# Half of the next image's values moved into layer 1, a new order of work behind the attention, and 16 row maxima moved out of it

## The edit

One of the two halves of the next image's values (24 products) leaves the start of the feed-forward part and goes behind the row maxima of layer 1, partly ahead of the transpose of the maxima and partly behind it. Of the 64 row maxima of the next image's group 0, 42 instead of 58 stay in the attention steps; 22 instead of 6 go among the feed-forward jobs, in five places. The projection, mean and transpose jobs there change places, on TensorE, VectorE and ScalarE alike. In layer 1 f and g are evacuated by halves, so that the first row maxima can be computed when half of f and g is there; four of the 16 maxima go ahead of the rest. The four reciprocals of the previous image's layer 1 move from steps 0 and 1 to steps 1 and 2.

```diff
     NEXT = ("vals0", "vals1", "q1", "k1")
-    LOOP_JOBS = (["vals0", "vals1"] + [f"up0_{j}" for j in range(4)] + ["down0"]
-                 + [f"up1_{j}" for j in range(4)] + ["down1", "f", "g", "q1", "h", "k1"])
+    LOOP_JOBS = (["vals0"] + [f"up0_{j}" for j in range(4)] + ["down0"]
+                 + [f"up1_{j}" for j in range(4)] + ["down1", "f", "g", "q1", "h", "k1", "vals1"])
     PAIR = {name: i % 3 for i, name in enumerate(LOOP_JOBS)}
+    PAIR["vals1"] = PAIR["q1"]
     NJ = len(LOOP_JOBS)
...
-    SPREAD = {1: (4, 4, 4, 5, 4, 4, 4, 4, 4, 4, 4, 5, 5, 5, 4, 0), 0: (0, 0, 4, 5, 5, 6, 5, 5, 4, 3, 4, 4, 3, 4, 3, 3)}
+    SPREAD = {1: (4, 3, 4, 5, 4, 4, 4, 4, 4, 5, 4, 5, 5, 5, 4, 0), 0: (0, 0, 3, 4, 4, 4, 4, 4, 3, 3, 3, 2, 2, 3, 2, 1)}
...
-    PREVIOUS = {0: [("x0 reciprocal", i, 0) for i in range(2)], 1: [("x0 reciprocal", i, 0) for i in range(2, 4)],
-                2: [("x0", n, 0) for n in range(NCH)], 4: [("x0 lo", 0, 0)]}
+    PREVIOUS = {1: [("x0 reciprocal", i, 0) for i in range(3)],
+                2: [("x0 reciprocal", 3, 0)] + [("x0", n, 0) for n in range(NCH)], 4: [("x0 lo", 0, 0)]}
...
-        segments["turn"] = maxima0 + [("turn", 0)] if more else []
+        segments["rest"] = maxima0[0:10] if more else []
         segments["proj"] = [("proj", 1, m) for m in range(CT)]
+        segments["rest2"] = maxima0[10:14] if more else []
         segments["mean2"] = [("mean", 1, 1)]
+        segments["rest3"] = maxima0[14:18] if more else []
         segments["var2"] = [("var", 1, 1)]
-        segments["layer1"] = maxima(2, range(KT))
+        segments["rest4"] = maxima0[18:22] if more else []
+        segments["turn"] = [("turn", 0)] if more else []
+        segments["layer1 first"] = [("max", 2, t, 0) for t in range(KT // 2)]
+        segments["layer1"] = [("max", 2, t, 1) for t in range(KT // 2)] + maxima(2, range(KT // 2, KT))
         segments["turn1"] = [("turn", 2)]
         return segments
...
-            return y[:, 0, 0:CH] if g + n == 0 else sq[:, 0, CH:2 * CH]
+            return {(0, 0): y[:, 0, 0:CH], (1, 1): y[:, 0, CH:2 * CH]}.get((g, n), sq[:, 0, CH:2 * CH])
...
-        READ["f"], READ["g"], READ["h"] = (fg_stacked, 1, 2), (fg_stacked, 2, 2), (vals1_ready, 1, 1)
...
                     last.then_inc(job_ready, 1)
+                elif name in ("f", "g"):
+                    last.then_inc(fg_half, 1)
...
-            def values(half):
-                for i in range(4):
+            def values(half, tiles=range(4)):
+                for i in tiles:
                     last = keys_first(pair(f"vals{half}")[:, i // 2, (i % 2) * C:(i % 2) * C + C], nrm, 4 * half + i,
                                       wqkv_s[:, :, :, 2 * C:3 * C])
-                last.then_inc(job_ready, 1)
+                if 3 in tiles:
+                    last.then_inc(job_ready, 1)
...
-            def hidden_down(it, n, beside=lambda: None):
+            def hidden_down(it, n, beside=lambda k: None):
                 name = f"down{n}"
                 for k in range(HT):
-                    if k == 3:
-                        beside()
+                    beside(k)
...
                 pe.wait_ge(exp_done, it * EXPS + L0_EXPS)
                 if pl.more:
                     values(0)
-                    ring(pl, it, "turn", 0, 4)
+                    ring(pl, it, "rest", 0, 3)
                 pe.wait_ge(ring_read, uses_up_to(pl, it, attention_uses[-1]))
-                if pl.more:
-                    values(1)
-                    ring(pl, it, "turn", 1, 4)
-                pe.wait_ge(sums_copied, it * 4 + 4)
                 pe.wait_ge(norm_split[1], it * NCH + 1)
                 up(0, 0)
-                ring(pl, it, "turn", 2, 4)
+                ring(pl, it, "rest", 1, 3)
+                pe.wait_ge(sums_copied, it * 4 + 4)
                 up(0, 1)
-                ring(pl, it, "turn", 3, 4)
+                ring(pl, it, "rest", 2, 3)
+                ring(pl, it, "proj")
                 up(0, 2)
-                ring(pl, it, "proj")
+                ring(pl, it, "rest2")
+                ring(pl, it, "mean2")
                 up(0, 3)
-                ring(pl, it, "mean2")
+                ring(pl, it, "rest3")
                 wait_pair(pe, pl, it, "down0")
-                hidden_down(it, 0, lambda: ring(pl, it, "var2"))
+                hidden_down(it, 0, lambda k: ring(pl, it, {1: "var2", 3: "rest4", 6: "turn"}[k]) if k in (1, 3, 6) else None)
                 pe.wait_ge(norm_split[1], it * NCH + NCH)
...
-                for n in range(NCH):
-                    pe.wait_ge(y2_split, it * NCH + n + 1)
-                    projection("f", wfhg_s, slice(0, 4 * DH), act, [n])
-                    projection("g", wfhg_s, slice(4 * DH, 7 * DH), act, [n])
+                pe.wait_ge(y2_split, it * NCH + 1)
+                projection("f", wfhg_s, slice(0, 4 * DH), act, [0])
+                projection("g", wfhg_s, slice(4 * DH, 7 * DH), act, [0])
+                if pl.more:
+                    wait_pair(pe, pl, it, "q1")
+                    projection("q1", wqkv_s, slice(P, C), nrm, [0])
+                pe.wait_ge(y2_split, it * NCH + NCH)
+                projection("f", wfhg_s, slice(0, 4 * DH), act, [1])
+                pe.wait_ge(fg_stacked, it * 4 + 2)
+                ring(pl, it, "layer1 first", 0, 2)
+                projection("g", wfhg_s, slice(4 * DH, 7 * DH), act, [1])
+
+                def k1_part(part):
+                    n = part // 3
+                    last = triple(pair("k1")[:, n, :], wqkv_s, slice(C + P, 2 * C), nrm, columns(n), range(CT),
+                                  range(part % 3 * 2, part % 3 * 2 + 2))
+                    if part == 5:
+                        last.then_inc(job_ready, 1)
+
+                if pl.more:
+                    projection("q1", wqkv_s, slice(P, C), nrm, [1])
+                ring(pl, it, "layer1 first", 1, 2)
+                pe.wait_ge(h_copied, it + 1)
+                wait_pair(pe, pl, it, "h")
+                for k in range(KT):
+                    last = pe.matmul(pair("h")[:, 0, k * DH:k * DH + DH], h_rows[:, k * P:k * P + P],
+                                     ident[NEG:P, NEG:P], start=True, stop=True)
+                last.then_inc(job_ready, 1)
+                pe.wait_ge(fg_stacked, it * 4 + 4)
+                if pl.more:
+                    wait_pair(pe, pl, it, "k1")
+                for i in range(6):
+                    ring(pl, it, "layer1", i, 6)
                     if pl.more:
-                        if n == 0:
-                            wait_pair(pe, pl, it, "q1")
-                        projection("q1", wqkv_s, slice(P, C), nrm, [n])
-                pe.wait_ge(fg_stacked, it * 2 + 2)
-                for i in range(8):
-                    ring(pl, it, "layer1", i, 8)
-                    if i == 3:
-                        pe.wait_ge(h_copied, it + 1)
-                        wait_pair(pe, pl, it, "h")
-                        for k in range(KT):
-                            last = pe.matmul(pair("h")[:, 0, k * DH:k * DH + DH], h_rows[:, k * P:k * P + P],
-                                             ident[NEG:P, NEG:P], start=True, stop=True)
-                        last.then_inc(job_ready, 1)
-                    if pl.more and i < 7 and i != 3:
-                        if i == 0:
-                            wait_pair(pe, pl, it, "k1")
-                        part = i if i < 3 else i - 1
-                        n = part // 3
-                        last = triple(pair("k1")[:, n, :], wqkv_s, slice(C + P, 2 * C), nrm, columns(n), range(CT),
-                                      range(part % 3 * 2, part % 3 * 2 + 2))
-                        if part == 5:
-                            last.then_inc(job_ready, 1)
+                        k1_part(i)
+                if pl.more:
+                    wait_pair(pe, pl, it, "vals1")
+                    values(1, range(1))
                 ring(pl, it, "turn1")
                 wait_read(pe, pl, it, "h")
+                if pl.more:
+                    values(1, range(1, 4))
+                    wait_read(pe, pl, it, "k1")
                 pe.wait_ge(ones_ready, 1 + (it + 1) * DMA)
                 pe.wait_ge(negm_placed, place_no(pl, it, 2) * DMA)
                 for kt in range(KT + 1):
                     if kt == 1 and pl.more:
-                        wait_read(pe, pl, it, "k1")
+                        wait_read(pe, pl, it, "vals1")
...
                 den_recip(it, 1, 1)
                 if pl.more:
                     vals_evac(pl, it, 0)
-                    vals_evac(pl, it, 1)
+                quot_split(it, 1, 1)
                 hidden(pl, it, 0)
-                quot_split(it, 1, 1)
                 hidden(pl, it, 1)
                 hidden(pl, it, 2)
+                norm_square(pl, it, 1, 1)
                 hidden(pl, it, 3)
-                norm_square(pl, it, 1, 1)
                 norm_guess(pl, it, 1, 1)
```

(62 more changed lines are left out.)

## What the kernel has to compute

```python
# layer 0, per image; s = 1024 positions, 256 channels
x_ln = layer_norm(x_flat, g1, beta1)
q, k, v = split(x_ln @ w_qkv.T)                    # 8 heads of 32
attn = softmax(q @ k.T * 32 ** -0.5)               # over keys, per head
y = x_flat + (attn @ v) @ w_proj.T + b_proj
y = y + relu(layer_norm(y, g2, beta2) @ w1.T + b1) @ w2.T + b2
# layer 1, per image
f, g, h = wf @ y + bf, wg @ y + bg, wh @ y + bh    # 32 x 1024 each
attn = softmax(f.T @ g)                            # over keys
x0 = h @ attn.T
out = (wv @ x0 + bv) * gamma + y
```

## Where the time went without the edit

| what | before |
|---|---|
| time, median of 3 runs | 4249.07 us (4248.11 to 4251.34) |
| time of the profiled execution | 4251.28 us |
| span of the profiled execution | 4249.5 us |
| TensorE busy (PE) | 3925.0 us, 92% |
| TensorE weight loads (PEld) | 2128.6 us, 50% |
| VectorE busy (DVE) | 2500.9 us, 59% |
| ScalarE busy (ACT) | 2095.4 us, 49% |
| GpSimd busy (POOL) | 413.9 us, 10% |
| mean granted TensorE clock | 0.957 |
| one row-maximum reduction, VectorE | 682 ns |
| the same job (first up product) of two images in a row | starts at 1594.94 and 1850.94 us |

### Its profile

How to read it: one execution, slowest core, us unless ns; L and a number is a source line. 1 busy time by engine, 2 the same in 40 slices (tenths; PEclk the granted TensorE clock), 3 DMA queues, 4 the chain that set the end, 5 groups by cost and what they waited for, 6 DMA issues and landing times.

```text
span 4249.5 us, 51218 instructions
## 1 busy us (share of the span) xinstructions
PE 3925.0 (92%) x19892; PEld 2128.6 (50%) x19892; DVE 2500.9 (59%) x3698; ACT 2095.4 (49%) x3345; POOL 413.9 (10%) x330
## 2 busy tenths in 40 slices
PE   4998999999999998999999999999999999999987
PEld 3445464554645445464554645446464554645534
DVE  2764756656566564756656566564756656566534
ACT  1354645545465454545545454454645545455453
POOL 2100101001010100101001010110101001010000
PEclk9799999999999999999999999999999999999998
DMA  2111101111020111101111020111101111020100
GB/s 75 46 31 43 48 21 40 31 48 43 27 63 22 41 31 43 48 21 40 31 43 48 21 60 22 49 31 43 48 21 40 31 43 48 21 51 20 50 1 11
DMA packets 55202, 158.54 MB, mean 37 GB/s; under 512 B 14800, under 2 KB 17584, under 8 KB 54960
## 3 DMA queue, kind: packets, MB, share of 16 engines
q1 hardware_dynamic: 54960, 155.26, 13.8%
HBM read 36.91 MB, written 16.78 MB: 13 GB/s over the span
## 4 chain that ended last, share of the span: by engine, by line
PE 77%; DVE 11%; ACT 7%; issue 2%; DMA 1%; POOL 1%; SPq 0%; ACTq 0%; POOLq 0%; DVEq 0%
PE lin L665 12%; PE lin L557 12%; PE lin L668 10%; PE lin L643 10%; PE maxp L607 10%; DVE mx L1133 5%; PE lin L687 4%; PE lin L607 4%; PE lin L794 3%; PE maxp L557 3%; PE lin L651 2%; PE lin L574 2%; ACT pr L883 2%; PE maxp L619 1%; ACT pr L970 1%
## 5 line engine op out<-in xcount | busy, mean ns | idle before, releaser
L883 ACT ACTIVATE pr<-lin 128x512 f32<-128x512 f32 x2048 | 1077.8, 601 | 820.2 <-PE lin L643 817.8
L1133 DVE TENSOR_REDUCE mx<-maxp 128x1 f32<-128x512 f32 x1671 | 1095.3, 682 | 549.1 <-PE maxp L607 546.1
L643 PE MATMUL lin<-qs,ks 97*128 97x512 f32 x2048 | 776.9, 426 | 64.2 <-ACT pr L883 59.0
L607 PE MATMUL maxp<-ks,qs 96*128 96x512 f32 x1671 | 737.0, 460 | 52.2 <-DVE mx L1133 22.4
L1133 DVE TENSOR_REDUCE mx<-lin 128x1 f32<-128x512 f32 x633 | 431.5, 682 | 269.4 <-PE lin L607 267.0
L665 PE MATMUL lin<-pr,vals 128*32 128x512 f32 x4096 | 558.5, 618 | 0.0
L668 PE MATMUL lin<-pr,ones 128*32 128x512 f32 x4096 | 545.3, 605 | 0.0
L643 PEld LDWEIGHTS lin<-qs,ks 97*128 97x128 f32 x2048 | 382.3, 190 | 322.6 <-ACT pr L883 206.4
L607 PEld LDWEIGHTS maxp<-ks,qs 96*128 96x128 f32 x1671 | 322.4, 197 | 420.4 <-DVE mx L1133 316.9
L557 PE MATMUL lin<-act,w_s 128*128 128x512 f32 x1536 | 375.0, 398 | 19.1 <-DVE act L1205 19.1
L557 PEld LDWEIGHTS lin<-act,w_s 128*128 128x128 f32 x1536 | 288.7, 190 | 92.2 <-DVE act L1205 22.7
(11 more groups left out here) (145 smaller groups left out, 4000.3 us busy)
## 6 DMA issues: line engine op xcount, KB each, us to landing
qs<-xc SPq DMA_DIRECT2D x192, 128.0 KB, 2.4
ks<-y SPq DMA_DIRECT2D x192, 128.0 KB, 2.4
qs<-act SPq DMA_DIRECT2D x192, 128.0 KB, 2.3
ks<-act SPq DMA_DIRECT2D x192, 128.0 KB, 2.4
xc<-in_x SPq DMA_DIRECT2D x16, 1024.0 KB, 4.9
xin<-in_x SPq DMA_DIRECT2D x16, 1024.0 KB, 7.0
out_y<-y SPq DMA_DIRECT2D x32, 512.0 KB, 2.7
xc<-in_w SPq DMA_DIRECT2D x2, 512.0 KB, 4.6
```

Of the source, the lines that this page charges most:

```text
L607: last = pe.matmul(bank, q[:, t * P:t * P + P], k[:, columns(n)], start=True, stop=True)
L643: pe.matmul(score_banks[unit % 3], ks[0:NEG + 1, h, kt * P:kt * P + P], qs[0:NEG + 1, h, columns(n)], start=True, stop=True).then_inc(scor ...
L883: nc.scalar.activation(probabilities(unit), score_banks[unit % 3], ACT.Exp, scale=SCALE).then_inc(exp_done, 1)
L1133: V.tensor_reduce(mx[:, n, item:item + 1], bank, AX.X, ALU.max).then_inc(ring_read, 1)
```

## Expected

It took TensorE to bound the kernel where work goes away, and VectorE to set layer 1's end. Terms -3.7 + 0.5 - 1.5 - 1.5 - 0.3 = -6.5 us per image, over 15 images -98 us, gave 4155 us, range 4095 to 4215 us.

## Timing with the edit

Run time went up by 0.83%.

| what | before | after |
|---|---|---|
| time, median | 4249.07 us | 4285.86 us (4273.31 to 4293.14) |
| ratio to before | 1 | 1.0083, 95% interval 1.0065 to 1.0101 |
| span of the profiled execution | 4249.5 us | 4280.4 us (its own time 4282.44 us) |
| VectorE busy | 2500.9 us | 2544.0 us |
| TensorE busy | 3925.0 us | 3956.1 us |

The account below looks back on a forecast made before the run.

Parts of the forecast that it names:

- What the attention gives back: Group 0's attention steps, TensorE the bound: 16 row maxima fewer at 0.23 us each take 3.7 us off each image.
- The stretch behind the attention: Values and feed-forward jobs: 16 products return (+3.7 us), half the values goes (-3.1 us), TensorE stops at groups; put at +0.5 us.
- slack in the second half's normalisation: Behind the attention: part of the 10.9 us of added reductions runs beside that normalisation, where TensorE and VectorE have slack.
- The earlier maxima: Layer 1, where VectorE sets the end: starting four maxima on half of f and g saves some 1.5 us per image.
- The clock: Layer 1 and behind it, clock 0.86 and 0.82: a busier TensorE should win back about 1.5 us per image.
- The later reciprocals: Previous image's layer 1 reciprocals, moved to attention steps 1 and 2: they free 0.3 us per image.
- The way to the other side: Behind the attention VectorE becomes the bound, delaying work by 7 us, and the clock falls: about 4260 us; slower 0.07.

## Afterwards

### Why the prediction was wrong

**The main cause.** The 16 row maxima that went from the attention to the feed-forward jobs cost far more there than they free: taken back alone (all else of the change kept, the variance ahead of its step's products in both kernels), they moved the kernel from 4241.8 to 4068.2 us, 11.6 us per image. Behind the attention they cost 13.5 us. Of that, 16 x 0.23 = 3.7 us is TensorE's own time. 5.9 us went when the reductions among the jobs were cut to a quarter of their columns (0.686 to 0.289 us each) with every TensorE product kept, so they are VectorE's reduction time as TensorE feels it: two ring banks hold two maxima, TensorE stands until VectorE has emptied one, and in most images its clock then falls. From the first up to the first down product the stage took 24.6 us where the clock stayed at 1.00 and 26.2 us at 0.93, so some 1.6 us of the 5.9 us are the clock. The remaining 3.9 us no run takes apart. In one image with short reductions two stops, of 1.33 and 1.14 us, stand where VectorE has other work in its order ahead of the reductions; the short reductions themselves are in it too.

**What the attention gives back, predicted 3.7 us per image from 16 products of 0.23 us.** Steps 0 to 13 of the last 16, which carry these maxima, became 3.0 us shorter with the whole change. The maxima alone (taken back, all else kept) are worth 1.9 us there, for 13 of them, and 0.2 us in steps 14 and 15, for the other three: 2.1 us where 3.7 us were forecast. Some 0.6 us of the miss is the clock, which was 0.98 in steps 0 to 13 without them and 0.99 with them. The rest is a limit that TensorE's busy time does not show. In the kernel before, a step with five maxima took 4.17 us and one with six 4.76 us, but one with four took 3.94 us, and step 1, which has none, 3.98 us; in the kernel after, steps with four and with three both take 3.94 us. Step 1's fourth score product in the kernel before, and the wait for ScalarE ahead of it:

```profile
1775.45 0.49 PE L643 MATMUL lin<-qs,ks 97*128 97x512 f32 x1 [0.72 <-ACT pr L883]
```

The chain of waits of the kernel after (start, duration, what) over two steps, four maxima in the first:

```profile
1807.93 1.00 PE lin L675 x8
1808.93 0.86 PE lin L678 x8
1811.88 1.00 PE lin L675 x8
1812.87 0.86 PE lin L678 x8
1814.16 0.70 PE lin L653 x3
1815.82 0.99 PE lin L675 x8
```

From 1811.88 to 1815.82 the step has three maxima and is no shorter: its fourth score product waits for an exponential that frees its bank (0.42 us idle of the weight loads ahead of it, released by ScalarE). Where a step carries nothing but maxima, TensorE only waits instead below four of them.

**The stretch behind the attention, predicted at +0.5 us.** This is the step that failed. It measured +6.8 us (39.1 to 45.9). The prediction added TensorE's own time for the 16 products (+3.7 us) and took off the values that left (-3.1 us). That is +0.6 us already, so its +0.5 us puts the stops at nothing. It saw that 10.9 us of added reductions exceed VectorE's 8.1 idle us and that TensorE would stop at the groups, but set the stops off against slack in the second half's normalisation. They were not set off: both engines run fixed orders and take turns, so each stands idle for part of the time while the other works. From the first up to the first down product VectorE was busy 18.3 of 25.8 us, not full, and the stage grew by 8.2 us.

**Not in the prediction: the variance.** The shorter list of step 14 moved the variance behind the step's probabilities-times-values products. Put back alone it gave 44 us (4285.9 to 4241.8), 2.9 us per image: ScalarE's idle time ahead of its guess went from 3.00 back to 0.71 us, and the mean granted clock of the last two steps from 0.88 to 1.00. The prediction read the new counts as numbers of maxima alone, and not as positions of what else is dealt out with them.

**Layer 1.** The earlier maxima were put at 1.5 us, and their stage, f and g to the first scores, became 1.7 us shorter with the values in it; its mean clock rose from 0.89 to 0.95, so the two are not separated. The clock was put at 1.5 us, and the stage from the first scores to the next image gave 3.1 us, with 1.00 in it where it was at 0.75 before. With the values put back in their old place the kernel took 4346.1 us, 60 us more than the changed kernel. Together layer 1 gave 4.8 us where 3.0 us were forecast: mechanism right, size too small.

**The first 16 steps.** The later reciprocals were put at 0.3 us. In the 8 of 14 images in which the clock stayed at 1.00, these steps took 77.06 us instead of 77.3 us; that includes one maximum that went from step 1 to step 9. In the other six the clock fell in them and they took 78.5 us or more, which makes the mean 0.4 us longer. Why it falls there in some images is open.

**The sum.** Attention without its last two steps -2.6, steps 14 and 15 +2.9, behind the attention +6.8, layer 1 -4.8: +2.4 us per image by the unrounded means, where -6.5 was forecast (which makes 4151.6 us from 4249.07, and not the 4155 us stated). The way to the other side that the prediction named, with a chance of 0.07 for slower, is close to what came: 7 us behind the attention and a lower clock. Its reason, VectorE as the bound, is not: VectorE had idle time there. Without the 16 maxima the rest of the change made the kernel 181 us faster than before, 12.1 us per image.

### What to carry to other kernels

Idle time of a partner engine is usable only when it lies where the work arrives: before moving work into a stretch, lay out both engines' orders side by side, and count how many items fit into the buffers between them before one engine must stop. Moving work off a busy engine pays only down to the next limit, which steps of different load in the same trace already show: here the step without any maximum took as long as the one with four. And where a list is dealt out in parts, changing its length moves everything else in it: look at what crosses a boundary.

### What the runs showed of the hardware

A GpSimd addition and VectorE subtractions, each with two SBUF operands, took longer when they ran at the same time. Timeline of GpSimd, then a piece of the chain, kernel after:

```profile
1876.46 2.19 POOL L479 TENSOR_TENSOR sq<-y 128x512 f32<-128x512 f32 x1 [31.81 <-DVE y L1195]
```

```profile
1876.38 3.36 DVE qs L1264 x2
```

It took 2.19 us where the same addition took 1.28 us before, and beside it VectorE's two splits took 3.44 us, where one alone takes 1.22 us. The sum fits turns: GpSimd behind the first split, the second split behind GpSimd. The Trainium skill, "SBUF — State Buffer", section "SBUF: two separate sides", says that the two share a port pair which one holds for a whole instruction, and that a VectorE operation with two SBUF inputs takes part in that; the trace agrees, with 1.0 us lost by VectorE. It is not the main cause of the loss: with the 16 maxima back in the attention VectorE's splits take the same 3.44 us, and the stage took 17.3 us. But in the kernel after the two splits are in the chain, ahead of the reductions for which TensorE stands, so up to 1.0 us per image of the loss can be theirs; no run takes it out.
